# Expert weights of a mixture-of-experts tile: copied by ScalarE, addressed by register, in place of a DMA on SyncE's queue

## The diff under test

ScalarE copies w1 and b1 of a tile (516 numbers per partition) into `stage_w` with an ACTIVATE whose source address comes from a register; four copies are made ahead of the first tile and then one after each tile's ReLUs. VectorE reads b2 directly from `w_pack`, by register. Both engines load the expert numbers of four tiles at a time. SyncE's queue holds only the rows and the pads.

```diff
-            sp.wait_ge(pack_loaded, 48)
...
-            def stage_weights(f, i, n):
-                expert = load4(sp, ENGINE.SP, expert_of[f], i, E - 1)
-                for j in range(n):
-                    m = number(f, i + j)
-                    if m >= WEIGHT_SLOTS:
-                        freed = m - WEIGHT_SLOTS + 1
-                        sp.wait_ge(h_done, freed)
-                        sp.wait_ge(relu_done, freed)
-                        sp.wait_ge(residual_ready, freed)
-                    w = m % WEIGHT_SLOTS
-                    sp.dma_start(stage_w[:, w:w + 1, :],
-                                 w_pack[:, bass.ds(expert[j], 1), :]).then_inc(w_staged[w], 16)
...
-                    load_rows(f, *quads[0])
-                    for q in range(1, len(quads) + 1):
-                        if q < len(quads):
-                            load_rows(f, *quads[q])
-                        if q >= 2 or g > 1:
-                            stage_weights(f, *quads[q - 1])
-                        if g == LAST - 1 and q == len(quads):
-                            store_pads(f)
+                    for quad in quads:
+                        load_rows(f, *quad)
+                    if g == LAST - 1:
+                        store_pads(f)
...
+                def stage_weights(i):
+
+                    if i % QUAD == 0:
+                        if i in listed:
+                            act.wait_ge(tabled, listed[i] + 1)
+                        for j, value in enumerate(load4(act, ENGINE.Activation, expert_of[f], i, E - 1)):
+                            expert[i + j] = value
+                    n = number(f, i)
+                    if n >= WEIGHT_SLOTS:
+                        act.wait_ge(relu_done, n + 1 - WEIGHT_SLOTS)
+                    nc.scalar.activation(stage_w[:, n % WEIGHT_SLOTS, :], w_pack[:, bass.ds(expert[i], 1), 0:STAGED],
+                                         ACT.Copy).then_inc(w_staged, 1)
+
+                for i in range(STAGES):
+                    stage_weights(i)
                 for i in range(WORK):
                     relu(i)
+                    if i + STAGES < WORK:
+                        stage_weights(i + STAGES)
...
                 def add_residual(i):
                     n, s = number(f, i), ring(f, i)
-                    w = n % WEIGHT_SLOTS
-                    dve.wait_ge(w_staged[w], 16 * (n // WEIGHT_SLOTS + 1))
...
-                        out=residual[:, n % 3, :], in0=stage_w[:, w, HID + HC:PACK], scalar=0.5,
+                        out=residual[:, n % 3, :], in0=w_pack[:, bass.ds(expert[i], 1), STAGED:PACK], scalar=0.5,
...
+                        if i % QUAD == 0:
+                            load_experts(i)
                         add_residual(i)
...
-                    pe.wait_ge(w_staged[w], 16 * (n // WEIGHT_SLOTS + 1))
+                    pe.wait_ge(w_staged, n + 1)
```

More of the change, by code:

```diff
@@ L94, in macaron_kernel @@
     PACK = HID + HC + D
+    STAGED = HID + HC
     WEIGHT_SLOTS = 6
     AHEAD = 2
+    STAGES = 4
     DEEP = 4
@@ L258, in macaron_kernel @@
         y_rows = sb("y_rows", [P, RING, OUT_W])
-        stage_w = sb("stage_w", [P, WEIGHT_SLOTS, PACK])
+        stage_w = sb("stage_w", [P, WEIGHT_SLOTS, STAGED])
         x_stage = sb("x_stage", [P, DEEP, D])
@@ L297, in macaron_kernel @@
         rows_loaded = [sem(f"rows_loaded{q}") for q in range(QUADS)]
-        w_staged = [sem(f"w_staged{w}") for w in range(WEIGHT_SLOTS)]
+        w_staged = sem("w_staged")
         x_staged, xT_done, xT_copied = sem("x_staged"), sem("xT_done"), sem("xT_copied")
@@ L390, in _ @@
                     sp.wait_ge(tabled, list_no[f, g] + 1)
-                    if g == 1:
-                        stage_weights(f, *quads[0])
                     wait_landed(sp, pool_no["rows", (f, g), groups[f, g][1] * R - 1])
@@ L479, in relu @@
                     last.then_inc(relu_done, 1)
+                listed = {spans[k][0]: list_no[k] for k in spans if k[0] == f}
+                expert = {}
+                def stage_weights(i):
[11 more added lines that the diff above has]
+                    stage_weights(i)
                 for i in range(WORK):
                     relu(i)
+                    if i + STAGES < WORK:
+                        stage_weights(i + STAGES)
                     if i in chores:
@@ L530, in _ @@
                         deviation(("ffn0", at))
+            act.wait_ge(pack_loaded, 48)
             experts(0, {})
@@ L765, in stage, with load_experts @@
                                             ALU.subtract, ALU.mult).then_inc(x_staged, 1)
+                listed = {spans[k][0]: list_no[k] for k in spans if k[0] == f}
+                expert = {}
+                def load_experts(i):
+                    if i in listed:
+                        dve.wait_ge(tabled, listed[i] + 1)
+                    for j, value in enumerate(load4(dve, ENGINE.DVE, expert_of[f], i, E - 1)):
+                        expert[i + j] = value
                 def copy_xT(i):
@@ L923, in _ @@
             whole(list_tiles((0, 3)))
+            dve.wait_ge(pack_loaded, 48)
             experts(0, {})
```

## The program it belongs to

```python
x = x + 0.5 * ffn(layernorm(x), ...)     # 8 experts, each token goes to its top-1
x = x + attn(layernorm(x), ...)          # 16 heads, strided segments
x = x + 0.5 * ffn(layernorm(x), ...)     # the same experts again

# ffn:
logits = xf @ gate_w.T + gate_b
top1 = argmax(logits)
for e in range(8):
    h = relu(xf @ w1[e].T + b1[e])       # 128 -> 512
    y = h @ w2[e].T + b2[e]              # 512 -> 128
    out += where(top1 == e, y, 0)
```

## Where the time went without the edit

| | before |
|---|---|
| time, median of 3 | 521.53 us |
| profiled execution | 522.37 us, span 520.5 us |
| TensorE (PE) busy | 433.7 us, 83% |
| VectorE (DVE) busy | 321.2 us, 62% |
| ScalarE (ACT) busy | 274.3 us, 53% |
| GpSimd (POOL) busy | 267.3 us, 51% |
| stage_w<-w_pack | 142 transfers of 322.0 KB |
| tile_rows<-sorted_rows | 142 transfers of 68.0 KB |
| all DMA | 90.22 MB, mean 173 GB/s |

### One profiled run, no edit

The page is one execution under the profiler, slowest core; times in us unless marked ns, Lnnn a source line. Parts: engine busy times, 40 slices in busy tenths (PEclk is TensorE's granted clock), DMA queues, the critical chain, the costliest instruction groups (busy, mean ns, idle before and its releaser), DMA issues.

```text
span 520.5 us, 13269 instructions
## 1 busy us (share of the span) xinstructions
PE 433.7 (83%) x3914; PEld 409.5 (79%) x3914; DVE 321.2 (62%) x1229; ACT 274.3 (53%) x862; POOL 267.3 (51%) x288
## 2 busy tenths in 40 slices
PE   2999329999969999826797887687799999699994
PEld 1899329999969999824576666566799999699994
DVE  0648775666635666513779999887686854355551
ACT  0422006566635655406789788565455666266552
POOL 1047776666666657720000046263776776576554
PEclk9999999999989999955879888866799999799998
DMA  8962356688658876257000001042576686687740
GB/s 234 324 210 78 132 170 226 209 283 283 245 149 293 277 253 224 76 141 199 2 1 2 1 34 55 18 151 69 185 274 233 217 297 221 202 284 253 251 156 18
DMA packets 73189, 90.22 MB, mean 173 GB/s; under 512 B 11517, under 2 KB 49666, under 8 KB 72992
## 3 DMA queue, kind: packets, MB, share of 16 engines
q1 hardware_dynamic: 63760, 71.24, 41.6%
q0 software_dynamic: 8640, 17.52, 10.5%
q10 hardware_dynamic: 720, 0.60, 0.5%
HBM read 23.82 MB, written 19.62 MB: 83 GB/s over the span
## 4 chain that ended last, share of the span: by engine, by line
PE 57%; DVE 16%; DMA 14%; issue 5%; ACT 3%; POOL 2%; SPq 1%; POOLq 0%; ACTq 0%; DVEq 0%
PE classes L1042 18%; PE bank L1031 12%; DMA x<-y_rows,tile_rows 9%; PE classes L1031 6%; PE classes L987 5%; PE bank L977 3%; PE bank L1080 3%; PE bank L1021 3%; DVE row_max L856 2%; DVE probs L858 2%; DVE stats_sb L586 2%; DMA out_x<-y_rows,tile_rows 2%; ACT k_by_head L513 2%; PE classes L1101 2%; POOL x L447 2%
## 5 line engine op out<-in xcount | busy, mean ns | idle before, releaser
L439 POOL DMA_INDIRECT sorted_rows<-x_sb,rows x128 | 124.2, 970 | 169.3 <-DVE rows L691 121.9
L476 ACT ACTIVATE hT<-bank,stage_w 128x128 f32<-128x128 f32 x380 | 108.6, 369 | 94.5 <-PE bank L1031 91.4
L1042 PE MATMUL classes<-w_sb,hT 128*128 x1136 | 151.8, 278 | 0.0
L1042 PEld LDWEIGHTS classes<-w_sb,hT 128*128 128x128 f32 x1136 | 139.9, 194 | 0.6 <-issue 0.6
L1031 PE MATMUL bank<-xT,stage_w 128*128 128x128 f32 x760 | 104.4, 282 | 0.1
L1031 PEld LDWEIGHTS bank<-xT,stage_w 128*128 128x128 f32 x760 | 96.4, 199 | 0.4 <-issue 0.4
L447 POOL DMA_INDIRECT out_x<-y_rows,tile_rows x71 | 70.2, 988 | 41.9 <-DVE y_rows L786 16.0
L447 POOL DMA_INDIRECT x<-y_rows,tile_rows x71 | 70.3, 990 | 37.0 <-DMA x<-y_rows,tile_rows 16.6
L770 DVE COPY xT<-bank 128x128 f32<-128x128 f32 x142 | 41.2, 291 | 77.3 <-PE bank L1021 74.5
L476 ACT ACTIVATE hT<-classes,stage_w 128x128 f32<-128x128 f32 x188 | 53.8, 369 | 45.7 <-PE classes L1031 45.7
L763 DVE TENSOR_SCALAR x_stage<-tile_rows 128x128 f32<-128x128 f32 x142 | 50.1, 358 | 17.6 <-DMA tile_rows<-sorted_rows 16.7
(11 more groups left out here) (114 smaller groups left out, 504.1 us busy)
## 6 DMA issues: line engine op xcount, KB each, us to landing
stage_w<-w_pack SPq DMA_DIRECT2D x142, 322.0 KB
tile_rows<-sorted_rows SPq DMA_DIRECT2D x142, 68.0 KB
x_sb<-x SPq DMA_DIRECT2D x16, 268.0 KB, 5.2
x_sb<-in_x SPq DMA_DIRECT2D x16, 256.0 KB, 5.5
w_pack<-in_w SPq DMA_DIRECT2D x1, 2048.0 KB, 9.3
w_sb<-in_w SPq DMA_DIRECT2D x1, 2048.0 KB, 10.8
sorted_rows<-x_sb,rows POOLq DMA_INDIRECT x128
sorted_rows<-filler SPq DMA_DIRECT2D x17, 68.0 KB, 5.4
```

The costliest lines, as they stand in the source:

```text
L439: pool.indirect_dma_start(out=sorted_rows, out_offset=bass.IndirectOffsetOnAxis(ap=rows[k][:, t:t + 1], axis=0), in_=x_sb[:, groups[k][0] ...
L476: last = nc.scalar.activation(hT[:, n % HIDDEN, c, :], bank[n % HIDDEN][:, c * P:(c + 1) * P], ACT.Relu, bias=stage_w[:, n % WEIGHT_SLOTS, ...
L1042: last = nc.tensor.matmul(bank[4 + n % 2][:, 0:D], hT[:, n % HIDDEN, c, :], w2_sb[:, bass.ds(expert[i], 1), c, :], start=(c == 0), stop=(c ...
```

## Timing with the edit

Run time went down by 3.0%.

| | before | after |
|---|---|---|
| time, median of 10 | 521.34 us (517.74 to 523.30) | 505.26 us (503.19 to 509.89) |
| ratio to before | | 0.9702, 95% interval 0.9668 to 0.9736 |
| profiled execution | 522.37 us, span 520.5 us | 503.89 us, span 502.0 us |
| TensorE (PE) busy | 433.7 us | 428.8 us |
| ScalarE (ACT) busy | 274.3 us | 347.9 us |

The account below looks back on a forecast made before the run. The prediction took TensorE to set the pace in both expert stretches. From 521.5 us it took 13.9 for the pauses and 1 for lighter DMA traffic, and added 1 for new work: 507.6 us, between 502 and 517 us.

Parts of the forecast that it names:

- The pauses: One TensorE pause in each expert stretch (140:180, 440:480), put down to SyncE's order; both should go, 13.9 us.
- ScalarE has room: Per 1.90 us tile, four ReLUs take 1.14 us, leaving 0.76 us free; the added copy costs 0.59 busy, 0.65 alone.
- the allowance of 1 us: 1 us added to the forecast time for the work the change adds on ScalarE and VectorE.
- the rival: Register loads and addressing make ScalarE's turn 2.05 us, the new pace; 21 us, about 529 us; chance of slower 0.10.
- Traffic on the DMA queues: The 142 transfers of 322 KB leave the DMA queues; the first stage's last stores land sooner, estimated at 1 us.

## Looking back

### Why the prediction was right

**The cause.** The kernel went from 521.34 to 505.26 us (ratio 0.9702, 0.9668 to 0.9736) because SyncE's queue no longer ties the loading of rows to the freeing of weight slots. In the kernel before, the rows of tile 40 stood in that in-order queue behind the weights of tile 39, eight pad stores and their landing; they came late in both feed-forwards, and TensorE paused 4.34 and 4.37 us and restarted slowly. When only SyncE's waits for weight slots were put back into the new kernel, with no weight transfer at all, both pauses came back (4.90 and 2.73 us) and it took 518.15 us: 12.9 of the 16.1 us were lost. The whole gain also needed the weight transfers to leave the DMA queues: with them alone put back, into a buffer that nothing reads, the new kernel had no pause but took 515.00 us.

**The pauses, said to be worth 13.9 us: right.** The prediction counted missing matmuls (63 and 62 of 361 in 40 us) and blamed the order of the queue. The two expert stages became 6.6 and 6.8 us shorter (143.3 to 136.8 and 144.6 to 137.8, with rounding), 13.4 in all, and the stretches that had held 298 and 299 matmuls hold 361. Counting the matmuls of a stretch, not its idle time, caught the slow restart too: the idle time alone is 8.7 us. The granted clock of the stretch with the pause was 0.91, and after it seven matmuls took 1.85 us instead of 0.94.

**ScalarE has room: right, and no run shows the allowance of 1 us.** The copy was estimated at 0.59 to 0.65 us from an operation of nearly its size, and took 0.65 us; 0.12 of that overlaps the ReLUs before it, so ScalarE's busy time grew by 0.52 us a tile. Its turn of 1.90 us is 1.14 + 0.65 - 0.12 us of work and a wait of 0.23 us for TensorE. Cutting the copy to 4 columns, 0.22 us, left the time at 504.99 us. So the rival, that register addressing stretches ScalarE's turn to 2.05 us and the kernel to 529 us, did not occur. The page "ScalarE: Activation LUTs" of the Trainium skill (section "What ACT_TABLE_LOAD costs") gives 186 ns + 0.833 ns per element for an ACTIVATE with immediate scale and bias, by which 616 ns for 516 columns and 189 ns for 4 is the estimate; the traces show 649 and 221. The slope agrees, (649 - 221)/512 = 0.836 ns per element, and these copies with a register in their address are 32 to 33 ns above the page.

**Traffic on the DMA queues, said to be worth 1 us: right where it was looked for, and too small as the price of the traffic.** The prediction expected the first stage's last stores to land sooner. GpSimd's last scatter starts 3.4 us after TensorE's last matmul of the stage instead of 4.6, and the stretch between the first experts and attention shrank by 1.2 us. But that isn't the price of the traffic in the new kernel. With 322 KB a tile copied to a buffer that nothing reads, it took 515.00 us, 9.7 us more (by the ratios 0.9849 and 0.9702, 7.7 us more). Its expert stages ran without a pause (136.8 and 138.1 us), but GpSimd's scatters fell behind, so attention began 4.9 us later after the experts and the end came 2.7 us later. Another 1.9 us at the start and 1.5 us in attention are of the size by which those stages differ between executions. In the kernel before most of this backlog was hidden, since each pause of TensorE let GpSimd catch up: over the first the delay from a result to its scatter fell from 22.1 to 16.3 us. So the parts don't add: freeing the order alone, with traffic still there, gave 6.3 us; removing the traffic while keeping the order gave 3.2 us; both give 16.1 (by the ratios 7.9, 3.6 and 15.5). The prediction gave 13.9 us to the order by itself. Its sum came out, and partly by luck, because the same change also removes the traffic, which would have taken about half of the gain back.

**The missing step.** The prediction named one bad place, the weights and then the pads ahead of tile 40's rows, and my first experiment took the pads alone to be it. Storing them earlier in the kernel before gave 518.48 us only: TensorE then waited 2.36 and 2.11 us for weights, at the new place of the stores. The shared queue, with a lead of some four tiles, had no room for 4 to 5 us of other work at either of the two places. The page "DMA: Bandwidth & Descriptors" of the Trainium skill (section "Rules for kernel authors") advises to issue a DMA early and to wait for its semaphore late. This case agrees: the kernel after issues the row loads of tile 40 at 120.31 us instead of 149.46, and VectorE's wait for row loads, 16.7 us in all in the kernel before, is gone.

**What stays open.** Attention was 2.1 us shorter in the profiled execution (138.9 to 136.8). It was 137.1 us in the new kernel with ScalarE's copy cut to 4 columns, and 138.3 to 140.0 in the three other kernels tried, which have the traffic, the pauses or both. No run separates that from the differences between executions. Of the 18.5 us between the two profiled spans, 1.9 are at the start, which varies in this way in both kernels; that is most of the difference from the 16.1 us of the medians. Whether VectorE's direct read of the second bias matters was not tried alone.

### What to carry to other kernels

If one in-order queue serves two streams, one that waits for buffers to come free and one that only needs to be early, the second inherits the waits of the first; find it by a pause that comes back at the same tile and whose releaser is a small, late load, and take one stream off the queue rather than shuffle its entries. Price such a pause by the work missing from its stretch, not by its idle time. And before crediting lighter traffic with little, ask which engine's backlog the present pauses are hiding: here it showed when they went and the traffic stayed.

### What the runs showed of the hardware that was not expected

- A copy from SBUF to SBUF of 128x516 float32 with a register in its address takes ScalarE 649 ns, of 128x4 221 ns.
- In the stretch from 15 to 53 us three executions show 205 matmuls at a granted clock of 1.00, and three show 216, 218 and 223 at 0.52 to 0.53, and the latter start the experts 1.9 to 2.7 us earlier. No run here explains why the lower recorded clock goes with more matmuls.
- GpSimd starts indirect scatters one behind the other every 1.29 us. With a tile every 1.90 us it gains 0.6 us a tile: in the kernel after it scattered the first result of the first experts 32.2 us late and that of tile 60 still 3.2 us late; with the weight traffic put back the last eleven scatters stood one behind the other (208.42 to 221.36).
